# Query weights padded per head in the first transfer, and the modulation columns made inside layer 0

**Profiler page.** The page is one execution under the profiler, slowest core; times in us unless marked ns, Lnnn a source line. Parts: engine busy times, 40 slices in busy tenths (PEclk is TensorE's granted clock), DMA queues, the critical chain, the costliest instruction groups (busy, mean ns, idle before and its releaser), DMA issues.

```text
span 84.2 us, 1657 instructions; the slowest of 8 cores (82.5 to 84.2 us)
## 1 busy us (share of the span) xinstructions
PE 79.1 (94%) x658; PEld 67.5 (80%) x658; DVE 39.5 (47%) x88; ACT 25.4 (30%) x74; POOL 23.0 (27%) x34
## 2 busy tenths in 40 slices
PE   1999999999999999999999999999799999999970
PEld 1599688887799589688699999599686989999950
DVE  0000039962553213327557496549879723428420
ACT  6000080065600060055331313351042562036410
POOL 6720000000002139950000820029999100330000
PEclk9999999999999999998888999998889999999999
DMA  1489989899999620027496495969000000000001
GB/s 20 153 187 312 248 259 278 296 368 350 337 364 276 253 89 18 0 31 296 171 230 268 115 385 173 276 183 350 27 0 0 0 0 8 0 0 0 0 0 62
DMA packets 3607, 13.44 MB, mean 160 GB/s; under 512 B 400, under 2 KB 784, under 8 KB 3344
## 3 DMA queue, kind: packets, MB, share of 16 engines
q1 hardware_dynamic: 3600, 13.34, 49.7%
HBM read 13.21 MB, written 0.13 MB: 158 GB/s over the span
## 4 chain that ended last, share of the span: by engine, by line
PE 84%; DVE 7%; issue 3%; POOL 1%; ACT 1%; POOLq 0%; DVEq 0%
PE bank L489 16%; PE bank L334 11%; PE bank L501 9%; PE bank L540 7%; PE bank L509 5%; PE bank L412 4%; PE bank L583 4%; PE bank L395 4%; PE bank L530 4%; DVE max_cols L699 4%; PE bank L384 3%; PE bank L340 2%; PE bank L403 2%; PE bank L518 2%; PE bank L438 1%
## 5 line engine op out<-in xcount | busy, mean ns | idle before, releaser
L489 PE MATMUL bank<-x,wqk 128*128 128x128 f32 x128 | 16.5, 286 | 0.1
L489 PEld LDWEIGHTS bank<-x,wqk 128*128 128x128 f32 x128 | 15.7, 201 | 0.3 <-DVE x L219 0.3
L312 POOL TENSOR_TENSOR wo<-wo,gate_bc 128x1024 f32<-128x1024 f32 x4 | 9.4, 2358 | 17.1 <-DMA wo<-w_out_dram 17.0
L334 PEld LDWEIGHTS bank<-const-float32-1.0 128*128 128x128 f32 x78 | 12.3, 237 | 1.8 <-issue 1.5
L334 PE MATMUL bank<-const-float32-1.0 128*128 128x128 f32 x78 | 13.5, 329 | 0.0
L650 ACT ACTIVATE prob<-bank,nmax 128x128 f32<-128x128 f32 x16 | 5.7, 363 | 10.0 <-DVE nmax L755 9.9
L540 PE MATMUL bank<-wo,at 128*128 128x256 f32 x32 | 8.5, 394 | 0.0
L195 POOL TENSOR_SCALAR var_eps<-moments 128x1 f32<-128x1 f32 x2 | 0.5, 230 | 29.0 <-DVE moments L191 29.0
L501 PE MATMUL bank<-wv,x 128*128 128x512 f32 x16 | 7.9, 619 | 0.0
L748 DVE SCALAR_TENSOR_TENSOR qk<-bank,qk_b 128x512 f32<-128x512 f32 x8 | 5.5, 686 | 3.5 <-PE bank L489 3.4
L530 PEld LDWEIGHTS bank<-prob_t,v_sb 128*128 128x128 f32 x32 | 5.2, 203 | 1.9 <-issue 1.6
(11 more groups left out here) (94 smaller groups left out, 112.1 us busy)
## 6 DMA issues: line engine op xcount, KB each, us to landing
wqk<-w_qk_dram SPq DMA_DIRECT2D x8, 512.0 KB, 12.9
wv<-w_v_dram SPq DMA_DIRECT2D x4, 512.0 KB, 11.1
wo<-w_out_dram SPq DMA_DIRECT2D x4, 512.0 KB, 10.6
exp<-w_dram SPq DMA_DIRECT2D x2, 1024.0 KB, 6.3
ada<-ada_w_dram SPq DMA_DIRECT2D x2, 768.0 KB, 6.7
rows_bc<-rows_dram SPq DMA_DIRECT2D x1, 512.0 KB, 13.3
w_o<-wo_t_dram SPq DMA_DIRECT2D x1, 256.0 KB, 10.0
head<-front_dram SPq DMA_DIRECT2D x1, 193.0 KB, 2.5
```

What stands on the lines that cost most here:

```text
L312: pool.tensor_tensor(wo[:, g, :, :], wo[:, g, :, :], gate_bc[:, 0, :].unsqueeze(1).to_broadcast([P, HPG, DIM]), ALU.mult)\
L334: pe.matmul(bank[:, 0:P], ones, ones, start=True, stop=True)
L489: mm = pe.matmul(bank_qk[p % 2][:, w * D:(w + 1) * D], wqk[:, p, k, w, :], x1[:, k, :], start=(k == 0), stop=(k == KT - 1))
```

**Timings so far.**

| | us |
|---|---|
| two timed runs | 86.56 and 153.76 (median 120.16) |
| the profiled execution, its own time | 86.04 |
| its span, slowest core (the eight: 82.5 to 84.2) | 84.2 |
| PE busy | 79.1 (94%), of it idle products (L334) 13.5 |
| DVE / ACT / POOL busy | 39.5 / 25.4 / 23.0 |
| chain that ended last | PE 84%, DVE 7% |
| mean granted clock of TensorE, eight cores | 0.962 to 0.969 of full |

**Reference program.**

```python
# layer 0: x (B, 128, 256), 8 heads of 16
q = xt @ Wq.T                                   # keys and values are q too
logits = (q q^T / 4 * cmask + (1 - cmask) * NEG) * rmask
x = x + transpose(softmax(logits) @ q @ Wo.T)
# layer 1: 16 heads of 128, MLP 1024
shift1, scale1, gate1, shift2, scale2, gate2 = split(cond @ ada_w + ada_b, 6)
x1 = ln(x) * (1 + scale1) + shift1
x = x + gate1 * (softmax(q k^T / sqrt(128)) @ v @ out_w + out_b)   # q, k, v = x1 @ qkv_w + qkv_b
x2 = ln(x) * (1 + scale2) + shift2
x = x + gate2 * (gelu(x2 @ ffn_w1 + ffn_b1) @ ffn_w2 + ffn_b2)
```

**Change tried.** The query weights come with 32 columns per head, zeros behind the 16 of the query, in the first transfer (193 KB becomes 257 KB by the shapes). So one 128-column product makes a whole tile of four heads. The mask row's 1 is added by DVE as a third column of `role`. Six idle products stand before the queries instead of thirteen, and nothing makes them wait. The modulation weights come in three transfers of 512 KB; the four columns for the first layer norm are made within layer 0, between the scores. The order of the other loads changes, and ACT reads the gates behind its half of the modulation. The core of the diff:

```diff
@@ -55,11 +55,11 @@
-FIRST_BUSY, LN_BUSY = 13, (4, 3)
-X_IN, W_Q, ROLES = 0, T, T + P
-FRONT = ROLES + 2
+FIRST_BUSY, LN_BUSY = 6, (4, 3)
+X_IN, W_REP, ROLES = 0, T, T + TILES * P
+FRONT = ROLES + 3
 MASK, TEMB, ADA_B, QKV_B, B1 = 0, T, T + 2, T + 14, T + 62
...
@@ -93,15 +94,16 @@
         x_in = head[:, X_IN:X_IN + T]
-        w_q = head[:, W_Q:W_Q + P]
-        role = head[:, ROLES:ROLES + 2]
+        w_rep = head[:, W_REP:ROLES].rearrange("p (g n) -> p g n", g=TILES)
+        w_q = head[:, W_REP:ROLES].rearrange("p (h r) -> p h r", r=HEAD_ROWS)[:, :, 0:DK]
+        role = head[:, ROLES:ROLES + 3]
         tab = sb("tab", [P, TABLE])
...
         ident = sb("ident", [P, P])
-        ada = sb("ada", [P, KT, 6 * DIM])
+        ada = sb("ada", [P, 3, KT, 2 * DIM])
         temb_wide = sb("temb_wide", [P, KT, P])
...
@@ -114,11 +116,9 @@
-        mask_row = sb("mask_row", [1, P])
         w_o = sb("w_o", [P, 2, 2, P])
...
         ones = nc.const_aps.tensor(1.0, [P, P], F32)
-        ones_row = nc.const_aps.tensor(1.0, [1, T], F32)
         left = sb("left", [P, TILES, T])
...
@@ -165,7 +165,7 @@
         bank_sums, bank_context, bank_out0 = (banks[0], banks[4]), (banks[1], banks[5]), banks[6]
-        bank_gates, bank_mod = banks[2], (banks[3], banks[0])
+        bank_gates, bank_mod = banks[2], (banks[5], banks[0])
...
@@ -224,6 +224,9 @@
         def _(sp):
+            def load_ada(part):
+                sp.dma_start(ada[:, part, :, :].rearrange("p k n -> p (k n)"), ada_w[part]).then_inc(s(f"ld_ada{part}"), 16)
             def load_qk(p):
...
@@ -236,20 +239,21 @@
             sp.wait_ge(s("ld_front"), 16)
-            for k in range(KT):
-                sp.dma_start(ada[:, k, :], ada_w[k]).then_inc(s("ld_ada"), 16)
-            load_chunk("v", 0)
+            load_ada(0)
             sp.dma_start(w_o[:, :, :, :], wo_t).then_inc(s("ld_w_o"), 16)
             load_qk(0)
-            load_chunk("v", 1)
+            load_ada(1)
+            load_qk(1)
+            load_chunk("v", 0)
             sp.dma_start(rows_bc[:, :], rows.partition_broadcast(P)).then_inc(s("ld_rows"), 16)
-            load_qk(1)
             load_chunk("o", 0)
             load_qk(2)
+            load_chunk("v", 1)
+            load_qk(3)
+            load_chunk("o", 1)
+            load_qk(4)
             load_chunk("v", 2)
-            load_chunk("o", 1)
-            load_qk(3)
-            load_qk(4)
+            load_ada(2)
...
@@ -272,12 +276,9 @@
         def _(pool):
-            pool.memset(mask_row[:, :], 0.0).then_inc(s("zeroed"), 1)
             pool.memset(ident[:, :], 0.0).then_inc(s("zeroed"), 1)
             pool.memset(ones_c[:, :, :], 0.0).then_inc(s("zeroed"), 1)
-            pool.wait_ge(s("zeroed"), 3)
-            pool.memset(mask_row[:, :].rearrange("p (j r) -> p j r", j=TILE_HEADS)[:, :, MASK_ROW:MASK_ROW + 1], 1.0)\
-                .then_inc(s("constants"), 1)
+            pool.wait_ge(s("zeroed"), 2)
             pool.affine_select(out=ident[:, :], in_=ident[:, :], compare_op=ALU.not_equal, fill=1.0, base=0,
...
@@ -333,24 +334,15 @@
-            def mask_rows(g):
-                if g == 0:
-                    pe.wait_ge(s("constants"), 4)
-                pe.matmul(bank_z[g][:, 0:T], mask_row[:, :], ones_row, start=True, stop=False)
             def queries(g):
...
                     pe.wait_ge(s("ld_front"), 16)
-                for j in range(TILE_HEADS):
-                    h, o = TILE_HEADS * g + j, HEAD_ROWS * j
-                    mm = pe.matmul(bank_z[g][o:o + DK, 0:T], w_q[:, h * DK:(h + 1) * DK], x_in[:, :], start=False, stop=True)
-                mm.then_inc(s("queries"), 1)
+                pe.matmul(bank_z[g][:, 0:T], w_rep[:, g, :], x_in[:, :], start=True, stop=True).then_inc(s("queries"), 1)
...
                 for k in range(2):
-                    mm = pe.matmul(bank_values[:, k * P:(k + 1) * P], x_in[:, k * P:(k + 1) * P], w_q[:, :],
+                    mm = pe.matmul(bank_values[:, k * P:(k + 1) * P], x_in[:, k * P:(k + 1) * P], w_q,
                                    start=True, stop=True)
...
@@ -371,6 +363,8 @@
                 pe.wait_ge(s("row_max"), TILE_HEADS * (g + 1))
+                if g == 0:
+                    pe.wait_ge(s("constants"), 3)
                 for k in range(2):
...
@@ -378,6 +372,8 @@
                 pe.wait_ge(s("left_with_max"), g + 1)
+                if g == 1:
+                    pe.wait_ge(s("modulation"), 1)
                 for k in range(2):
...
@@ -387,12 +383,11 @@
-            def modulation(l):
-                for i in range(4):
-                    col = 6 * l + i
+            def modulation(l, columns):
+                for i in columns:
                     for k in range(KT):
-                        mm = pe.matmul(bank_mod[l][:, i:i + 1], ada[:, k, col * P:(col + 1) * P], temb[:, k:k + 1],
+                        mm = pe.matmul(bank_mod[l][:, i:i + 1], ada[:, 2 * l, k, i * P:(i + 1) * P], temb[:, k:k + 1],
                                        start=(k == 0), stop=(k == KT - 1))
...
@@ -400,8 +395,8 @@
                     pe.wait_ge(s("temb_wide"), 1)
-                pe.matmul(bank_gates[:, :].rearrange("p (g n) -> p g n", g=2), temb_wide[:, k, :],
-                          ada[:, k, :].rearrange("p (h g n) -> p h g n", h=2, g=3)[:, :, 2, :],
+                    pe.wait_ge(s("ld_ada1"), 16)
+                pe.matmul(bank_gates[:, :], temb_wide[:, k, :], ada[:, 1, k, :],
                           start=(k == 0), stop=(k == KT - 1)).then_inc(s("gate_products"), 1)
...
@@ -444,8 +439,6 @@
-            for g in range(TILES):
-                mask_rows(g)
             keep_busy(FIRST_BUSY, bank_warm)
...
@@ -458,10 +451,12 @@
             scores_kq(0)
-            for h in range(TILE_HEADS + 1, NH0 - 1):
-                busy_after(h + 1, banks[h])
+            busy_after(TILE_HEADS + 2, banks[TILE_HEADS + 1])
+            pe.wait_ge(s("ld_ada0"), 16)
+            modulation(0, (0, 1))
             max_rows(1)
-            keep_busy(2, banks[5])
+            modulation(0, (2, 3))
             scores_kq(1)
...
@@ -470,11 +465,9 @@
             project(1)
-            pe.wait_ge(s("ld_ada"), 16 * KT)
-            modulation(0)
             for k in range(KT):
                 gates(k)
-            keep_busy(2, bank_warm)
+            keep_busy(1, bank_warm)
             ln_turn(pe, 0, bank_x1)
...
@@ -567,7 +560,8 @@
             out_project(PAIRS - 1)
-            modulation(1)
+            pe.wait_ge(s("ld_ada2"), 16)
+            modulation(1, range(4))
             keep_busy(LN_BUSY[0], bank_h[1])
...
@@ -634,10 +628,10 @@
+            ln_modulate_act(act, 0, bank_x1, x1)
             act.wait_ge(s("gate_products"), KT)
...
                .then_inc(s("gates_read"), 1)
-            ln_modulate_act(act, 0, bank_x1, x1)
...
@@ -688,7 +682,8 @@
                 dve.wait_ge(s("queries"), g + 1)
-                dve.tensor_tensor(left[:, g, :], bank_z[g][:, 0:T], mask_bc[:, :], ALU.mult).then_inc(s("left"), 1)
+                dve.scalar_tensor_tensor(left[:, g, :], bank_z[g][:, 0:T], role[:, 2:3], mask_bc[:, :], ALU.add, ALU.mult)\
+                   .then_inc(s("left"), 1)
...
@@ -716,7 +711,7 @@
-                dve.wait_ge(s("modulation_products"), l + 1)
+                dve.wait_ge(s("modulation_products"), 2 + l)
                 if l == 0:
...
@@ -731,13 +726,13 @@
             left_with_max(1)
+            modulation(0)
             dve.tensor_copy(temb_wide[:, :, :], temb[:, :].unsqueeze(2).to_broadcast([P, KT, P])).then_inc(s("temb_wide"), 1)
...
             ln_normal(dve, 0, bank_out0[:, 0:T])
-            modulation(0)
             ln_modulate_dve(dve, 0, bank_x1, x1)
...
@@ -843,16 +838,21 @@
+    rep = np.zeros((P, NH0, HEAD_ROWS), np.float32)
+    rep[:, :, 0:DK] = wq_t.reshape(P, NH0, DK)
     wo_t = np.zeros((4, 2, DK, 2, 2, D), np.float32)
...
         wo_t[:, half, :, :, half, :] = i["L0_cond_Wo"].T.reshape(2, 4, DK, D).transpose(1, 2, 0, 3)
+    ada_w = i["L1_cond_ada_w"].reshape(KT, P, 6, DIM)[:, :, [0, 1, 2, 5, 3, 4]].reshape(KT, P, 3, 2 * DIM).transpose(2, 1, 0, 3)
+    ada_w = ada_w.reshape(3, P, KT * 2 * DIM)
     qkv = i["L1_cond_qkv_w"].reshape(KT, P, 3, NH1, DH)
...
         "wo_t": wo_t.reshape(P, 2, 2, D),
-        "ada_w": i["L1_cond_ada_w"].reshape(KT, P, 6 * DIM),
+        "ada_w": c(ada_w),
         "w_qk": c(w_qk), "w_v": c(w_v), "w_out": c(w_out),
...
```

More of the change, by code:

```diff
@@ L70, in row_roles @@
     import numpy as np
-    t = np.zeros((P, 2), np.float32)
+    t = np.zeros((P, 3), np.float32)
     for j in range(TILE_HEADS):
@@ L74, in row_roles @@
         t[o:o + DK, 0] = DK ** -0.5
-        t[o + MASK_ROW] = NEG, -NEG
+        t[o + MASK_ROW] = NEG, -NEG, 1.0
         t[o + MAX_ROW, 1] = 1.0
@@ L863, in lay_out @@
     for b in range(CORES):
-        front = np.concatenate([i["x"][b], wq_t, row_roles()], axis=1)
+        front = np.concatenate([i["x"][b], rep.reshape(P, TILES * P), row_roles()], axis=1)
```

**Forecast.** PE was taken to set the end nearly everywhere. Gains of 4.7 + 1.4 - 0.6 = 5.5 us, of which 5.0 were taken, bring 86.3 to 81.3 us, range 79.5 to 84.3.

**Effect.** Run time went down by 3.4%.

The changed kernel takes 83.15 us (median; its profiled execution 83.22, span 81.4), the kernel before 86.14 us on the same chip: ratio 0.9663, 95% interval 0.9627 to 0.9698, so 3.4% faster. Some runs were disturbed (of these two kernels the first of each, 123.2 and 153.76 us) and are left out of this and every later ratio, so that a ratio can differ slightly from the quotient of two medians. PE is busy 76.5 us, of it 9.2 in idle products (13.5 before).

A forecast was written before the change was run, and what follows sets the result against it.

The forecast's parts named there:

- The early start: Ahead of layer 0: six idle products and no wait for POOL start the queries 6.0 us earlier; net gain 4.7 us.
- less 1.2 us because queries and first scores would run at half speed: Start of layer 0: two query products and one group of scores at twice their length, partly hidden behind DVE's maxima.
- The step that failed: TensorE's clock: earlier queries and first scores probably still at half speed, costing about 1.2 us.
- The forecast's own way to slower: PE stays at half speed all through layer 0, adding some 12 us and ending near 92 us; chance of slower 0.07.
- About 1.4 us come off at the layer norm: Layer norm: 1.68 us of modulation columns leave the chain; input ready at 28.32 us, gates end near 29.6.
- 0.6 us back: Within layer 0: columns replace shorter idle products and DVE adds the bias before the second transposed scores, a 0.6 us loss.
- The allowance of 0.5 us: Whole kernel: 5.0 us taken of the 5.5 us sum, for waits on loads that all come 5 us earlier.

**Why the time lay in the range, and which step failed.**

The forecast was 81.3 us (79.5 to 84.3) from 86.3; the kernel took 83.15 against 86.14 us, ratio 0.9663 (0.9627 to 0.9698). The direction was right; of the forecast gain of 5.0 us, 3.0 came. The early start gave what was forecast, and a fall of TensorE's clock in the middle of layer 0, which the forecast did not have, took some 1.7 us of it back.

The main cause of the gain is the earlier start of layer 0. PE's first product stands at 0.76 us instead of 1.85, no mask rows are made (2.07 us), and the queries wait only for their transfer, until 3.83 us. On the slowest core the first scores start 5.40 us earlier, 6.20 instead of 11.60; over the middle of the cores it is 4.6 us. The forecast had 4.7: the queries 6.0 us earlier, less 1.2 us because queries and first scores would run at half speed. On the slowest core the queries came 5.87 us earlier and 0.47 of it was lost again. With the early start kept and the modulation columns put back in their old place, the kernel took 80.58 us beside 84.93 us for the kernel before on the same chip, ratio 0.9526. Of the start, the seven idle products that were left out are the smaller part: with thirteen of them again, in a kernel whose clock did not fall in layer 0, the time rose by 1.2 us and was still 0.0399 of 84.69 us, 3.4 us, below that of the kernel before. By subtraction most of that comes from PE no longer standing behind POOL and the mask rows, which let its idle products begin at 0.76 instead of 3.85 us; that part was not run by itself.

The step that failed is the clock. The forecast let PE run at half speed in the queries and the first scores and at full speed from there on. The queries were slow in part (1.51 to 2.08 us, where they take 1.03 at full speed), and the first scores ran at full speed (2.29 us in both kernels); but PE then lost its clock in the middle of layer 0. Behind the sixteen records of one-column modulation products, at 14.9 us on the slowest core, the granted clock fell from 1.00 to 0.50, on all eight cores, and on the slowest the stretch from the transposed scores of the second tile (`scores_kq(1)`) to the output projection took 8.63 us instead of 5.47: 3.16 us given back there. Six of the cores gave back about 1.5 us, among them those that had started last, so the kernel's time lost less than 3.16 us. With the same products at the same places moving 128 columns instead of one, no core fell and the kernel took 80.12 us beside 84.93, ratio 0.9464; against the 0.9663 of the change that puts the price of the fall at 0.0199 of 86.14, 1.7 us, most of the 2.0 us by which the gain fell short. With PE's new 0.34 us wait filled by idle products instead, all cores still fell and the ratio was 0.968. And with the columns alone moved in the kernel before, half the cores fell and it became slower, 86.97 beside 84.93 us, ratio 1.0225 (1.0132 to 1.0317). The forecast's own way to slower was near to this, a PE at half speed all through layer 0, but it had PE never reach full speed; what happened is that PE had it and lost it, to products that the profile counts as busy.

"About 1.4 us come off at the layer norm", where the modulation columns leave the chain: right, 1.42 us from the projection to layer 1 on the slowest cores, and for the reason given, as PE then waits for the normalised input (0.36 us). The times that the forecast named give 29.58 - 28.32 = 1.26 us; they end with the gates, and the transposes stood behind four more idle records, until 29.87 us.

"0.6 us back" within layer 0, for columns in place of shorter idle products and for DVE's bias: 1.00 us. The transposes of the second tile's maxima came 0.36 us later against those of the first than before, the second group of columns took 0.3 us more than the idle products in its place (0.95 against 0.61), and behind it PE waited 0.34 us for DVE's addition. The 1.42 and the 1.00 us together say that the move of the columns is worth 0.4 us where the clock holds, and that is what the cores that kept their clock showed with the columns alone moved in the kernel before: 18.8 us from first scores to layer 1 against 19.2.

The allowance of 0.5 us for waits on loads that all come 5 us earlier wasn't needed: in the traced execution PE waits for no weight transfer on any core, in either layer, and behind the start its longest wait is one of 0.5 us for DVE.

**What to carry to other kernels.**

Idle products that stand in gaps for the clock's sake were not replaced by work of equal length here: products that move one column each took about 0.1 us a record, as the idle ones do at full speed (0.11), and read as busy, and the clock fell behind them. Moving 128 equal columns instead cost 0.1 us for eight records and kept the clock. Look at the granted clock of every core in the stretch behind such a move, since the slowest core sets the time; and look for what stands ahead of the first real product: a wait for another engine and a mask written on TensorE held this one up longer than seven idle products did (its first idle product came 3.1 us later for them; the seven products cost 1.2 us of time).

**What the runs showed of the hardware.**

- The fall comes at different times and lasts differently from core to core with the same program: in the changed kernel it starts between 14.8 and 17.0 us and costs 1.5 us on six cores (20.4 against 19.0 us from first scores to layer 1 with 128-column products) and 3.0 us on two (22.0).
- One-column products do not always bring it. Over all timed runs on two chips, with the late start, thirteen first idle products and the columns inside layer 0, 16 of 32 cores fell; with six idle products and the columns in their old place behind the projection 5 of 32 (early start) and 15 of 40 (late start); in the kernel before, with thirteen, none of 112; and with 128-column products none of 64. So the first idle products have a share in it as well; how, and what decides it on a single core, stays open. The Trainium skill, page "TensorE: Matmul & The Clock Gate", Part 1, says that the clock is set by how busy PE has been recently. The fall itself agrees, but the profile's busy share did not tell the cases apart: 2.00 of 2.00 us ahead of the fall, and 2.00 of 2.00 with 128 columns and no fall.
- The start also differs by core. The kernel before's 26 idle records took 4.62 us on core 2 and 5.92 on core 4, so the first of them ran at half speed for unequal times; in the first microseconds the granted clock reads 1.00 all the same, so there only the length of a record tells. The same part of the Trainium skill's page says that one kernel "measures 6, 11, or 14 cold-MMs depending on the HAM phase at kernel start" (cold-MMs are products at the lower clock, HAM is the block that sets the clock). This trace agrees in kind: the number of slow records differs, here from core to core of one execution, and the eight cores' first scores spread over 1.3 us.
- On the first chip layer 1 has stretches at a granted clock of 0.81 before and after (0.81 from 40 to 50 us on cores 0 to 3 in both kernels); on the two other chips it stayed at 1.00 there in all six traces. The same page of the Trainium skill, Part 1, names a limiter of 13/16 once three cores of a die run dense products; the first chip's 0.81 fits it; the other two chips did not show it, with the kernel before neither (mean granted clock of 0.996 or more on every core in its fourteen runs there).
- The padded query weights bring nothing by themselves at equal speed: 1.03 us for both groups of queries in 4 records (early start, thirteen idle products), where sixteen narrow records took 1.07 in the kernel before.
